# Last pass of a warp-and-gate kernel: 25 pixels per partition turned in parts of 9, 8 and 8 over three banks each, gate rows one to a bank

## The edit

The eight PSUM banks become one tensor. The sampled tile is turned in three parts of 9, 8 and 8 pixels, each part in one of two slots of three banks; the gate rows use the two banks left, one row to a bank, with one sigmoid for each row and still one square for each two rows. VectorE subtracts three times instead of five. TensorE's order in a tile becomes: parts 0 and 1, gate rows 0 to 3, part 2, gate rows 4 to 7. The semaphore counts follow.

```diff
-PART = 5
-PARTS = RUN // PART
+PART_SIZES = (9, 8, 8)
+PARTS = len(PART_SIZES)
+PART_AT = tuple(sum(PART_SIZES[:j]) for j in range(PARTS))
...
-STEPS = ROWS // HALF
+SQUARES = ROWS // HALF
...
-        ps_a = ctx.enter_context(nc.psum_tensor("ps_a", [P, 4, 512], F32))
-        ps_b = ctx.enter_context(nc.psum_tensor("ps_b", [P, 4, 512], F32))
+        ps = ctx.enter_context(nc.psum_tensor("ps", [P, 8, 512], F32))
+        ps_a = ps[:, 0:4, :]
+        ps_b = ps[:, 4:8, :]
...
-        flat_a = ps_a[:, :, :].rearrange("p (h b) n -> p h (b n)", h=2)
+        turned = ps[:, 0:6, :].rearrange("p (h b) n -> p h (b n)", h=2)
...
                     def turn(j):
                         if not static or g >= 1 or j >= 2:
                             pe.wait_ge(s_df, g * PARTS + (j - 1))
-                        flat = flat_a[:, (k * PARTS + j) % 2]
-                        for r in range(PART):
-                            mm = pe.transpose(flat[:, r * P:(r + 1) * P], sampled[:, j * PART + r, :], ident[:, :])
+                        flat = turned[:, (k * PARTS + j) % 2]
+                        for r in range(PART_SIZES[j]):
+                            mm = pe.transpose(flat[:, r * P:(r + 1) * P], sampled[:, PART_AT[j] + r, :], ident[:, :])
                         mm.then_inc(s_st, 1)
 
                     def gate(j):
                         if not static or g >= 1 or j >= 2:
-                            pe.wait_ge(s_sg, g * STEPS + (j - 1))
-                        for h in range(HALF):
-                            mm = pe.matmul(ps_b[:, (j % 2) * 2 + h, 0:W], w_gt[:, :], f[:, j * HALF + h, :],
-                                           start=True, stop=True)
-                        mm.then_inc(s_gz, 1)
+                            pe.wait_ge(s_sg, g * ROWS + (j - 1))
+                        pe.matmul(ps[:, 6 + j % 2, 0:W], w_gt[:, :], f[:, j, :], start=True, stop=True
+                                  ).then_inc(s_gz, 1)
...
-                    for j in range(STEPS):
+                    for j in range(ROWS // 2):
                         gate(j)
-                    for j in range(2, PARTS):
-                        turn(j)
+                    turn(2)
+                    for j in range(ROWS // 2, ROWS):
+                        gate(j)
...
-                        for j in range(STEPS):
-                            act.wait_ge(s_gz, g * STEPS + (j + 1))
+                        for j in range(SQUARES):
                             rows = z_v[:, k % 2, j * HALF:(j + 1) * HALF, :]
-                            nc.scalar.activation(rows, ps_b[:, (j % 2) * 2:(j % 2) * 2 + HALF, 0:W],
-                                                 ACT.Sigmoid).then_inc(s_sg, 1)
-                            act.wait_ge(s_sg, g * STEPS + (j + 1))
+                            for y in range(j * HALF, (j + 1) * HALF):
+                                act.wait_ge(s_gz, g * ROWS + (y + 1))
+                                nc.scalar.activation(z_v[:, k % 2, y, :], ps[:, 6 + y % 2, 0:W],
+                                                     ACT.Sigmoid).then_inc(s_sg, 1)
+                            act.wait_ge(s_sg, g * ROWS + (j + 1) * HALF)
                             nc.scalar.activation(rows, rows, ACT.Square, bias=mhalf[:, 0:1]).then_inc(s_gq, 1)
...
-                        run = slice(j * PART, (j + 1) * PART)
+                        size = PART_SIZES[j]
+                        run = slice(PART_AT[j], PART_AT[j] + size)
...
-                            flat_a[:, (k * PARTS + j) % 2, 0:PART * P].rearrange("p (r q) -> p q r", r=PART),
+                            turned[:, (k * PARTS + j) % 2, 0:size * P].rearrange("p (r q) -> p q r", r=size),
...
-                    dve.wait_ge(s_gq, (g + 1) * STEPS)
+                    dve.wait_ge(s_gq, (g + 1) * SQUARES)
```

More of the change, by code:

```diff
@@ L46 @@
 RUN = ROWS * W // P
-PART = 5
-PARTS = RUN // PART
+PART_SIZES = (9, 8, 8)
+PARTS = len(PART_SIZES)
+PART_AT = tuple(sum(PART_SIZES[:j]) for j in range(PARTS))
+assert sum(PART_SIZES) == RUN
 AHEAD = 2
 HALF = 2
-STEPS = ROWS // HALF
+SQUARES = ROWS // HALF
 K8 = 8
```

## The program it belongs to

```python
prob = sigmoid(einsum('nchw,oc->nohw', feature, w_prob))
...
sampled = grid_sample_bilinear(feature, ngrid)
proped = sampled * prob + feature * (1.0 - prob)
return feature * prob + proped * (1.0 - prob)
```

## The kernel as it stood

| | |
|---|---|
| median of 3 runs | 2230.9 us (2229.62 to 2232.22) |
| profiled execution: its own time, its span | 2230.15 us, 2228.6 us |
| busy share of the span: PE, DVE, ACT | 80%, 77%, 59% |
| moved by DMA | 864.94 MB, mean 388 GB/s |
| matmul records of the gate rows (L683) | 1600 for 800 rows, 598.4 us busy |
| transposes of the last pass (L676) | 2500, 379.9 us busy |
| chain that ended last, largest shares | DMA 32%, PE 30%, DVE 23% |

### Profiler output for the unedited kernel

How to read it: one execution, slowest core, us unless ns; L and a number is a source line. 1 busy time by engine, 2 the same in 40 slices (tenths; PEclk the granted TensorE clock), 3 DMA queues, 4 the chain that set the end, 5 groups by cost and what they waited for, 6 DMA issues and landing times.

```text
span 2228.6 us, 27363 instructions
## 1 busy us (share of the span) xinstructions
PE 1781.5 (80%) x9000; PEld 1067.8 (48%) x9000; DVE 1713.9 (77%) x2562; ACT 1309.0 (59%) x1674; POOL 340.2 (15%) x307
## 2 busy tenths in 40 slices
PE   6999898978698798832688888878888878888886
PEld 3555455545354455421454555544454544554543
DVE  4544663476685763489999988999989999999998
ACT  6867666667465566521466555556656656655554
POOL 0000000030000525310466355400000000000000
PEclk9999999989799899966899999999999999999998
DMA  7999999999799999983799999999999999999996
GB/s 299 392 389 414 403 400 397 414 368 360 267 365 373 378 390 400 401 311 109 303 424 424 426 425 427 424 429 429 430 423 428 429 429 429 429 430 430 429 428 267
DMA packets 168827, 864.94 MB, mean 388 GB/s; under 512 B 27725, under 2 KB 76638, under 8 KB 117520
## 3 DMA queue, kind: packets, MB, share of 16 engines
q1 hardware_dynamic: 144624, 689.07, 77.2%
q10 hardware_dynamic: 14400, 163.85, 17.3%
q0 software_dynamic: 9696, 10.68, 1.4%
HBM read 516.95 MB, written 349.73 MB: 389 GB/s over the span
## 4 chain that ended last, share of the span: by engine, by line
DMA 32%; PE 30%; DVE 23%; issue 10%; ACT 3%; SPq 3%; DVEq 0%; ACTq 0%; POOLq 0%
DMA fbuf<-sampled_rows 18%; DMA ring<-x 11%; PE ps_a L647 6%; PE ps_a L676 6%; DVE obuf L1314 6%; PE ps_b L683 5%; DVE obuf L1306 4%; PE ps_b L617 4%; PE ps_a L627 4%; PE ps_b L647 3%; DVE first_only L1314 3%; DVE first_only L1306 2%; PE ps_b L627 2%; DMA steps<-obuf 1%; ACT fbuf L756 1%
## 5 line engine op out<-in xcount | busy, mean ns | idle before, releaser
L778 ACT ACTIVATE zbuf<-ps_b 128x800 f32<-128x800 f32 x400 | 329.4, 823 | 507.4 <-PE ps_b L683 498.1
L676 PE MATMUL ps_a<-ident,fbuf 128*128 128x128 f32 x2500 | 379.9, 295 | 287.2 <-DMA fbuf<-sampled_rows 133.8
L683 PE MATMUL ps_b<-ring,w_gt 128*128 128x400 f32 x1600 | 598.4, 521 | 5.2 <-ACT zbuf L778 5.1
L676 PEld LDWEIGHTS ps_a<-ident,fbuf 128*128 128x128 f32 x2500 | 288.1, 148 | 412.1 <-DVE obuf L1306 230.9
L683 PEld LDWEIGHTS ps_b<-ring,w_gt 128*128 128x128 f32 x1600 | 300.5, 198 | 252.0 <-ACT zbuf L778 88.3
L781 ACT ACTIVATE zbuf<-zbuf,mhalf 128x800 f32<-128x800 f32 x400 | 385.1, 963 | 13.0
L1306 DVE TENSOR_TENSOR obuf<-ps_a,ring 128x640 f32<-128x640 f32 x335 | 263.5, 819 | 44.2 <-PE ps_a L676 29.6
L756 ACT COPY fbuf<-ps_a 128x1024 f32<-128x1024 f32 x200 | 199.6, 1016 | 116.1 <-PE ps_a L647 116.1
L647 PE MATMUL ps_a<-first_only,mix 128*128 128x512 f32 x532 | 252.2, 606 | 11.2 <-ACT first_only L716 10.4
L1314 DVE SCALAR_TENSOR_TENSOR obuf<-zbuf,obuf 128x3200 f32<-128x3200 f32 x67 | 234.0, 3493 | 6.8
L1317 DVE TENSOR_TENSOR obuf<-ring,obuf 128x3200 f32<-128x3200 f32 x67 | 233.9, 3492 | 2.3
(11 more groups left out here) (192 smaller groups left out, 1680.8 us busy)
## 6 DMA issues: line engine op xcount, KB each, us to landing
ring<-x SPq DMA_DIRECT2D x200, 1600.0 KB, 17.0
fbuf<-sampled_rows SPq DMA_DIRECT2D x100, 1600.0 KB, 24.0
sampled_rows<-fbuf SPq DMA_DIRECT2D x100, 1536.0 KB, 8.6
out<-obuf ACTq DMA_DIRECT2D x67, 1600.0 KB, 11.7
out<-first_only ACTq DMA_DIRECT2D x33, 1600.0 KB, 11.6
products<-first_only SPq DMA_DIRECT2D x384, 25.0 KB
first_only<-products SPq DMA_DIRECT2D x48, 200.0 KB
obuf<-steps SPq DMA_DIRECT2D x24, 303.0 KB, 7.8
```

The lines of the kernel that those rows point to most:

```text
L676: mm = pe.transpose(flat[:, r * P:(r + 1) * P], sampled[:, j * PART + r, :], ident[:, :])
L683: mm = pe.matmul(ps_b[:, (j % 2) * 2 + h, 0:W], w_gt[:, :], f[:, j * HALF + h, :], start=True, stop=True)
L778: nc.scalar.activation(rows, ps_b[:, (j % 2) * 2:(j % 2) * 2 + HALF, 0:W], ACT.Sigmoid).then_inc(s_sg, 1)
```

## Expected

The prediction took DMA to bound the kernel before, and a serial circle of 14.4 to 16 us a tile the changed one. Against 11.4 us, 3.0 to 4.6 us more, taken as 3.9 over 100 tiles, gave 2620 us, range 2530 to 2690.

## Measured

Slower: a run takes 20.6% more time than it did.

The changed kernel took 2690.54 us (median of 5 runs, 2688.45 to 2694.11), the kernel before 2231.24 us beside it. The ratio is 1.2063 with a 95% interval of 1.205 to 1.2076: slower by 459 us.

A forecast was written before the change was run, and what follows sets the result against it.

The forecast's parts named there:

- What bounds the kernel before: Last pass: DMA engines full, share 1.01 at 429 GB/s, 11.4 us a tile; VectorE nearly as full, 11.1 us.
- Little to win from fewer subtractions: VectorE: two fewer operations save 0.3 us a tile; DMA bytes stay, so that alone would bring almost nothing.
- The serial circle in each tile: Last pass: first subtraction, part 2's transposes, later gate rows, sigmoids and squares, then VectorE's whole-tile operations run serially; 14.4 us.
- The circle at full clock, 14.4 us: Each tile: 7.4 us from subtraction 0 through the last square, plus 7.0 us for two whole-tile operations.
- The low clock, "about 1.5 us more": TensorE after waiting some 4 us: at clock 0.62, transposes and two gate rows take about 1.5 us more, giving 16 us.
- the 0.62 of the stretch that was used: TensorE's granted clock after a wait of 1.9 us, taken as the clock behind the wait before part 2.
- the stretches of ten transposes that were used: TensorE evidence for the low clock: ten transposes in 1.80 us instead of 1.10.
- The point, 3.9 us a tile and 2620 us: Forecast of 3.9 us more for each of 100 tiles, 2620 us for the changed kernel.
- the sum at full clock (3.0 us): Lower figure for the added time a tile: the 14.4 us circle against 11.4 us before.
- that at the low clock (4.6 us): Upper figure for the added time a tile: the 16 us circle at low clock against 11.4 us before.
- the forecast's own upper figure, 16.0 less 11.4: Top of the predicted added time, 4.6 us a tile, or 460 us over 100 tiles.

## Review

### Why the prediction was right in its mechanism and short in its size

- **The main cause.** The new order of TensorE's instructions made the kernel 459 us slower. Four of the eight gate rows of each tile were put behind the transposes of part 2, the last of the tile's three parts. These must wait for VectorE's first subtraction of the same tile, and VectorE's first whole-tile operation must wait for the squares of those gate rows. With all gate rows put ahead of part 2 again, and everything else of the change kept, the kernel took 2230.89 us, ratio 1.0001 to the kernel before. Of the price, 267 us are the order of the waits at full clock and 193 us the low clock that TensorE has behind its wait: with that wait filled by unused matmuls the kernel took 2497.05 us.
- **What bounds the kernel before: right as far as is shown.** It was said that the DMA engines are full in the last pass. It ran at DMA share 1.01 and 429 GB/s, and with the order put back it did so again; no run took bytes away.
- **Little to win from fewer subtractions: right.** It was argued that the two operations saved would hide under DMA. With the order put back VectorE was busy 183.17 us instead of 186.60 us in 200 us, and the time did not move.
- **The serial circle in each tile: right.** First subtraction, part 2, gate rows 4 to 7, their squares, the two whole-tile operations were named as the circle. In the trace VectorE waits 4.6 us a tile for the squares, where it was 0.1 us before (6.8 us in 67 tiles). With two gate rows behind part 2 instead of four, the circle was shorter and the kernel took 2443.28 us.
- **The circle at full clock, 14.4 us: near.** With TensorE's wait filled by unused matmuls, so that the granted clock stayed at 0.97 to 1.00, a tile took about 14.2 us (282 of VectorE's operations in 800 us, five a tile) and the kernel 2497.05 us. The sum was a little high because eight transposes (1.2 us) and two gate rows (1.5 us) were taken from means of the kernel before that hold stretches of low clock too; at 1.00 they took 1.09 and 1.36 us.
- **The low clock, "about 1.5 us more": the term that was mis-sized.** This is the step that failed. The low clock cost 2.0 us a tile, 16.2 less 14.2, or 193 us in all (2690.54 less 2497.05). TensorE waited 5.3 us ahead of part 2 in each tile, not some 4, and its granted clock was then 0.50, not the 0.62 of the stretch that was used: eight transposes took 1.97 us instead of 1.09, and at 0.64 the two gate rows took up to 2.68 us instead of 1.36. (In the stretches of ten transposes that were used, 1.80 and 1.10 us are the lengths of the stretches; the transposes took 2.03 and 1.31 us, with the same difference of 0.7 us.)
- **The point, 3.9 us a tile and 2620 us: too low, and the range with it.** It lay between the sum at full clock (3.0 us) and that at the low clock (4.6 us), as if some tiles would run at full clock. They did not: in 96 of the 97 tiles between 1100 and 2680 us TensorE waited 5.2 to 5.5 us and the eight transposes then took 1.97 us. (With two gate rows behind part 2, where the wait was 2.3 to 3.2 us, 11 of 59 tiles did keep the full clock.) The measured difference was 4.6 us. That this is the forecast's own upper figure, 16.0 less 11.4, is in part luck: the full-clock sum was 0.2 us too high, the low clock 0.5 us too low, and the tile of the kernel before was read as 11.4 us from one stretch, where it is 11.6 over a longer one (69 tiles in 800 us). The range ended at that sum, 2690 us, and left nothing above it; 2690.5 us was measured. The granted clock of 1.00 is TensorE's 2.4 GHz level and 0.50 its 1.2 GHz level.
- **A page beside it.** The Trainium skill, page "TensorE: Matmul & The Clock Gate", section "HAM oscillation — how this bites in real kernels", describes a loop whose wait for input lets the engine be throttled again, so that each burst starts cold, and advises an order of the loop that keeps TensorE warm. The trace agrees: the granted clock was 0.50 in the stretch looked at behind such a wait, with 1.97 us for eight transposes there and in nearly every other tile. Here the wait was for another engine and not for DMA, and filling it gave back 193 us.

### What to carry to other kernels

In these traces TensorE's matmuls ran in the order of the program, so a wait in the middle held back the matmuls behind it, also those that did not depend on that wait (in the tiles looked at gate rows 4 to 7 started behind part 2). Before work is moved behind a wait, ask who releases the wait and whether the moved work feeds that same engine: if so, the slack of a whole tile becomes one serial circle, and the pace is the sum along it. Price TensorE's part of such a circle at the low clock in full where the wait that the circle makes is as long as here (5.3 us in every tile).

### What the runs showed of the hardware

- The fall of the clock was 42% of the loss (193 of 459 us), though in the tile looked at it was low only over 5.5 us of 16.3 behind the wait (0.50, then 0.64).
- Extra work made the kernel faster: 600 unused matmuls in TensorE's waits took the changed kernel from 2690.54 to 2497.05 us.
- A wait's length alone did not tell the clock behind it. With two gate rows behind part 2, waits of 2.3 to 2.6 us left the transposes at 1.09 us in all 10 tiles, and waits of 3.1 to 3.2 us were followed by 1.97 us in 48 of 49; yet in the kernel before a wait of 1.9 us for DMA was followed by a granted clock of 0.62.
- A sigmoid of one row of 400 took 497 ns where two rows took 823 ns, so the eight single ones cost ScalarE 51 us more in all (380.1 against 329.4 us), and none of it showed in the time with the order put back (2230.89 us, with 367.0 us of sigmoids).
- With five parts the same split in the order cost nearly as much (2634.89 us), by another last link: in 45 of 51 tiles VectorE waited for transposes alone, those of part 3 behind the gate rows above all, and not for the squares.
